# Value products ahead of the second half of the projections, and a reordered opening of an attention and feed-forward layer

## The edit

In each attention step the value products of head `m-2` move ahead of `fill(m, 1)`. On VectorE, the sum of the previous head's value products (`o_t`) moves ahead of `biased(1)`. On the DMA queue the load of the next projection weight moves ahead of the spill.

In the opening, 26 matmuls on zeros stand first on TensorE, with 4 and 2 more further on. The first token tile and the identity matrix come in one array, and GpSimd copies the identity out. The first weight quarter is loaded from ScalarE's queue, token tile 1 is loaded ahead of quarters 1 to 3. The products of token tiles 0 and 1 both go by quarters: tile 1 is transposed before tile 0 reaches its quarters 2 and 3, and tile 1's products with the high part of the weight stand ahead of most of tile 0's products with the low part. Two of tile 0's low products stand early. The two fills of ones move from VectorE to GpSimd, and GpSimd begins the projection weights after the last tile is normalized. The core of the diff:

```diff
@@ -50,6 +50,7 @@
 EARLY = 2
 RAW, GU_RING, WD_RING, H_RING = 6, 4, 8, 8
 LAG, LATE = 2, 8
+FIRST_WARM = (26, 4, 2)
 KEEP_WARM = (18, 2)
 EPS = 1e-5
 SCALE = HD ** -0.5
...
@@ -311,13 +313,11 @@
                                      qk_dram[s][b][:, part, :].rearrange("(h d) t -> d h t", d=HD)).then_inc(stacked[s][b], 16)
 
             for n in range(OH):
-                sp.dma_start(x_in[0][:, n * N:(n + 1) * N], x[0:P, n * N:(n + 1) * N]).then_inc(x0_loaded[n], 16)
-            sp.dma_start(ident[:], ident_in).then_inc(ident_loaded, 16)
-            load_wv(0, KC // 2 - 1)
+                sp.dma_start(x0_ident[:, n * N:n * N + (N, N + P)[n]], x0[:, n * N:n * N + (N, N + P)[n]]).then_inc(x0_loaded[n], 16)
             for t in range(1, TT):
-                sp.dma_start(x_in[t][:], x[t * P:(t + 1) * P, :]).then_inc(x_loaded[t - 1], 16)
+                sp.dma_start(x_in[t], x[t * P:(t + 1) * P, :]).then_inc(x_loaded[t - 1], 16)
                 if t == 1:
-                    load_wv(KC // 2 - 1, KC // 2)
+                    load_wv(1, KC // 2)
             for n in range(RING):
                 load_wqk(n)
             sp.dma_start(bias_qk[:], b_qk).then_inc(c_in, 16)
...
@@ -334,8 +334,8 @@
                 sp.dma_start(k_stack[b][3 * HD:3 * HD + 2, :, :].rearrange("p h t -> p (h t)").bitcast(F32),
                              k_rows_dram).then_inc(rows_k, 16)
             for item in range(PRE):
+                load_wqk(item + RING)
                 spill(item)
-                load_wqk(item + RING)
                 gather(item)
 
             for m in range(HEADS):
...
@@ -343,9 +343,9 @@
                 item = (m + QK_LEAD) // ITEM_STEPS - 1
                 turn = m > 0 and m % ITEM_STEPS == 0 and item < 2 * GROUPS
                 if turn:
-                    spill(item)
                     if item + RING < 2 * GROUPS:
                         load_wqk(item + RING)
+                    spill(item)
                 c = m - WO_FIRST
                 if 0 <= c < KC:
 
...
@@ -418,15 +418,17 @@
 
         @block.tensor
         def _(pe):
-            pe.wait_ge(ident_loaded, 16)
-
             def values(half, t, first, last, dst):
 
                 order = [(pair, c) for pair in range(PASSES) for c in range(KC)]
-                if half == 0 and t == 0:
+                if half == 0 and t < 2:
 
                     order = [(pair, 2 * k + e) for k in range(KC // 2) for pair in range(2) for e in range(2)]
                     order += [(2, 2 * k + e) for k in (0, 1, 3, 2) for e in range(2)]
+                if half == 0 and t == 0:
+
+                    lows = order[4 * KC // 2:]
+                    order = order[0:4] + lows[0:2] + order[4:16] + lows[2:]
                 for r in range(first, last):
                     pair, c = order[r]
                     if half == 0 and pair < 2 and c % 4 == 0:
...
@@ -476,13 +478,29 @@
                         tr.then_inc(x_tr, 1)
 
 
+            def first_warm(count):
+                for _ in range(count):
+                    nc.tensor.matmul(proj_bank[0][:, 0:QW], q_stack[1][:, 0, 0:P], q_stack[1][:, 0, :], start=True, stop=True)
+
+            pe.wait_ge(zeros_ready, 1)
+            first_warm(FIRST_WARM[0])
+            pe.wait_ge(ident_ready, 1)
             transpose_x(0)
-            for t in range(TT - 1):
-                wait(pe, v_lo_ready, t - 1)
-                cut = VP // 2 if t else VP - KC // 2
-                values(0, t, 0, cut, v1_banks[t % 2])
-                transpose_x(t + 1)
-                values(0, t, cut, VP, v1_banks[t % 2])
+            first_warm(FIRST_WARM[1])
+            values(0, 0, 0, 4, v1_banks[0])
+            first_warm(FIRST_WARM[2])
+            values(0, 0, 4, 10, v1_banks[0])
+            transpose_x(1)
+            values(0, 0, 10, 18, v1_banks[0])
+            values(0, 1, 0, 4 * KC // 2, v1_banks[1])
+            values(0, 0, 18, VP, v1_banks[0])
+            values(0, 1, 4 * KC // 2, VP - KC // 2, v1_banks[1])
+            transpose_x(2)
+            values(0, 1, VP - KC // 2, VP, v1_banks[1])
+            pe.wait_ge(v_lo_ready, 1)
+            values(0, 2, 0, VP // 2, v1_banks[0])
+            transpose_x(3)
+            values(0, 2, VP // 2, VP, v1_banks[0])
             pe.wait_ge(xt_hi_ready, 2 * TT)
             pe.wait_ge(xt_lo_ready, 2 * TT)
             queries_keys(0, 0, QK)
...
@@ -569,7 +587,6 @@
                             tr = nc.tensor.transpose(tr_bank[i][:, j * P:(j + 1) * P],
                                                      probs[(m - 1) % 2][:, START[i] + j * P:START[i] + (j + 1) * P], ident[:])
                         tr.then_inc(p_tr, 1)
-                fill(m, 1)
                 if 0 <= m - 2 < HEADS:
 
                     n = m - 2
...
@@ -590,6 +607,7 @@
                                                   pt[n % 2][:, blocks[0]:blocks[-1] + 1:step, :],
                                                   start=(kb == 0 and part == 0), stop=(kb == TT - 1 and part == 1))
                     mm.then_inc(av_done, 1)
+                fill(m, 1)
 
             def transpose_y(t):
                 if t == 0:
...
@@ -730,11 +748,19 @@
                 nc.scalar.activation(qk_f[s][:], proj_bank[s][:, 0:w], ACT.Identity, bias=bias_qk[:, col:col + 1],
                                      scale=-SCALE if s == 0 else 1.0).then_inc(qk_out, 1)
 
-            for k in range(KC // 2):
-                if k < 2:
-                    x_high(0, k)
-                split_wv(k)
-            for t in range(1, TT):
+            act.wait_ge(const_ready, 1)
+            nc.scalar.activation(sq_bias[:, 0:1], neg_half[:], ACT.Copy).then_inc(table_ready, 1)
+            nc.scalar.dma_start(wv_raw[:, 0:2, :], w_v[0, 0]).then_inc(wv_loaded[0], 16)
+            split_wv(0)
+            for k in range(2):
+                x_high(0, k)
+            split_wv(1)
+            split_wv(2)
+            x_high(1, 0)
+            split_wv(3)
+            x_high(1, 1)
+            values_high(0, 0)
+            for t in range(2, TT):
                 for k in range(2):
                     x_high(t, k)
                 values_high(0, t - 1)
...
@@ -943,26 +969,34 @@
                 nc.vector.tensor_scalar(x_mean[:, t:t + 1], mean_var[:, norm % STATS, 0:1], 1.0, None, ALU.mult).then_inc(x_mean_ready, 1)
 
             nc.vector.memset(neg_half[:], -0.5).then_inc(const_ready, 1)
-            norm = statistics(halves_of(x_in[0]), [(loaded, 16) for loaded in x0_loaded])
+            def input_stats(t):
+                return statistics(halves_of(x_in[t]), [(loaded, 16) for loaded in x0_loaded] if t == 0 else [(x_loaded[t - 1], 16), ()])
+
+            def low_half_x(t, k):
+                low_half(x_banks[t % 2], xt_hi, xt_lo, t, k, xt_hi_ready, xt_lo_ready)
+
+            norm = input_stats(0)
             normalize(x_in[0], x_in[0], norm, xn_ready)
             keep_mean(norm, 0)
-            nc.vector.memset(v_st[0][:, :, :, 2, :].bitcast(F32), 1.0).then_inc(ones_ready, 1)
-            for t in range(TT):
-
-                if t + 1 < TT and t > 0:
-                    norm = statistics(halves_of(x_in[t + 1]), [(x_loaded[t], 16), ()])
-                low_rows(x_banks[t % 2], xt_hi, xt_lo, t, xt_hi_ready, xt_lo_ready)
-                if t == 0:
-                    norm = statistics(halves_of(x_in[t + 1]), [(x_loaded[t], 16), ()])
-                if t + 1 < TT:
-                    normalize(x_in[t + 1], x_in[t + 1], norm, xn_ready)
-                if t + 1 == TT - 1:
-                    keep_mean(norm, 1)
-                if t == 0:
-                    low_wv(0, KC // 2 - 1)
-                    nc.vector.memset(v_st[1][:, :, :, 2, :].bitcast(F32), 1.0).then_inc(ones_ready, 1)
-                if t >= 1:
-                    values_low(0, t - 1)
+            low_half_x(0, 0)
+            norm = input_stats(1)
+            low_half_x(0, 1)
+            normalize(x_in[1], x_in[1], norm, xn_ready)
+            for k in range(2):
+                low_half_x(1, k)
+            low_wv(0, KC // 2 - 1)
+            norm = input_stats(2)
+            normalize(x_in[2], x_in[2], norm, xn_ready)
+            values_low(0, 0)
+            norm = input_stats(3)
+            for k in range(2):
+                low_half_x(2, k)
+            normalize(x_in[3], x_in[3], norm, xn_ready)
+            keep_mean(norm, 1)
+            values_low(0, 1)
+            for k in range(2):
+                low_half_x(3, k)
+            values_low(0, TT - 2)
             dve.wait_ge(c_in, 16 * 5)
             nc.vector.tensor_scalar(bias_qk[:, 0:GROUPS], bias_qk[:, 0:GROUPS], -SCALE, None, ALU.mult).then_inc(const_ready, 1)
             values_low(0, TT - 1)
...
@@ -1031,7 +1065,6 @@
                             accum_out=neg_max[:, m % 2, i:i + 1]).then_inc(max_ready, 1)
 
                 biased(0)
-                biased(1)
                 if 0 <= m - 3 < HEADS:
 
                     n = m - 3
...
@@ -1042,6 +1075,7 @@
```

(29 more changed lines are left out.)

## The computation

```python
x = x + _layernorm(_L0_attn_ref(_layernorm(x, axis=-1), w_qkv, b_qkv, w_out, b_out), axis=-1)
x = x + _layernorm(_L0_ffn_ref(_layernorm(x, axis=-1), w_gate, s_gate, w_up, s_up, w_down, s_down), axis=-1)

# attention
q, k, v = split(x @ w_qkv.T + b_qkv)
scores = q @ k.T / sqrt(hd) + slopes * positions
scores = where(causal, scores, -1e9)
out = softmax(scores) @ v @ w_out.T + b_out
# feed-forward
h = silu((x @ w_gate.T) * s_gate) * ((x @ w_up.T) * s_up)
out = (h @ w_down.T) * s_down
```

## The kernel as it stood

| what | value |
|---|---|
| time, median of 3 runs | 358.54 us (357.79 to 359.22) |
| profiled execution, its own time | 358.55 us |
| its span, from the first to the last instruction, slowest core | 356.8 us |
| spans of the 8 cores | 354.5 to 356.8 us |
| TensorE busy (matmul) | 332.8 us, 93% of the span |
| VectorE / ScalarE / GpSimd busy | 246.7 / 213.0 / 133.2 us |
| TensorE share of the chain that ended last | 76% |
| DMA, mean | 203 GB/s |

### Its profile

The page is one execution under the profiler, slowest core; times in us unless marked ns, Lnnn a source line. Parts: engine busy times, 40 slices in busy tenths (PEclk is TensorE's granted clock), DMA queues, the critical chain, the costliest instruction groups (busy, mean ns, idle before and its releaser), DMA issues.

```text
span 356.8 us, 6095 instructions; the slowest of 8 cores (354.5 to 356.8 us)
## 1 busy us (share of the span) xinstructions
PE 332.8 (93%) x2116; PEld 295.5 (83%) x2116; DVE 246.7 (69%) x457; ACT 213.0 (60%) x369; POOL 133.2 (37%) x117
## 2 busy tenths in 40 slices
PE   2799999999999999999978999899999999999991
PEld 1488888888898888898867787799999999999980
DVE  4486144546566756868787859899988686778555
ACT  2432154566465657777978957568877566576322
POOL 0649369725365552759867412400000000000002
PEclk9989999999999999999999999999999999999996
DMA  6993488939467283898989251999999999830003
GB/s 203 321 316 112 104 194 227 200 122 190 124 140 188 78 178 99 208 254 210 187 258 306 116 178 57 300 323 328 350 344 335 342 355 328 290 130 2 0 3 122
DMA packets 25276, 72.43 MB, mean 203 GB/s; under 512 B 3429, under 2 KB 8693, under 8 KB 22550
## 3 DMA queue, kind: packets, MB, share of 16 engines
q1 hardware_dynamic: 25242, 71.99, 68.1%
HBM read 64.64 MB, written 7.42 MB: 202 GB/s over the span
## 4 chain that ended last, share of the span: by engine, by line
PE 76%; DVE 8%; issue 7%; ACT 3%; DMA 3%; POOL 1%; SPq 1%; DVEq 0%; ACTq 0%; POOLq 0%
PE bank L635 23%; PE bank L464 17%; PE bank L440 12%; PE bank L672 10%; PE bank L588 5%; PE bank L569 4%; DMA wv_raw<-in_w_v 3%; PE bank L561 3%; DVE probs L1028 2%; ACT pt_hi L777 2%; DVE o_lo L1016 1%; PE bank L511 1%; DVE o_t L1043 1%; PE bank L473 1%; ACT probs L770 1%
## 5 line engine op out<-in xcount | busy, mean ns | idle before, releaser
L1217 POOL TENSOR_TENSOR rstd<-var_eps,neg_half 128x1 f32<-128x1 f32 x10 | 5.7, 573 | 145.3 <-DVE var_eps L899 129.9
L1053 DVE TENSOR_TENSOR pt_lo<-bank,pt_hi 128x256 fp32r<-128x256 f32 x64 | 35.5, 558 | 25.1 <-ACT pt_hi L777 23.8
L983 DVE TENSOR_REDUCE w_max<-gu_raw 128x1 f32<-128x1024 int32 (+1 forms) x44 | 51.9, 1184 | 0.0
L794 ACT ACTIVATE gu_hi<-gu_raw 128x1024 fp32r<-128x1024 int32 (+1 forms) x44 | 45.2, 1035 | 8.7 <-DMA gu_raw<-in_w_gu 8.6
L635 PE MATMUL bank<-yt_hi,gu_hi 128*128 128x256 f32 x344 | 48.2, 283 | 0.3 <-ACT yt_hi L806 0.3
L635 PE MATMUL bank<-yt_lo,gu_hi 128*128 128x256 f32 x344 | 48.3, 283 | 0.0
L635 PEld LDWEIGHTS bank<-yt_hi,gu_hi 128*128 128x128 f32 x344 | 45.4, 191 | 2.1 <-issue 0.6
L1028 DVE CUSTOM_DVE_ANT_0 probs<-bank,mask 128x256 f32<-128x256 f32 x64 | 33.0, 553 | 19.4 <-PE bank L561 19.4
L635 PEld LDWEIGHTS bank<-yt_lo,gu_hi 128*128 128x128 f32 x344 | 44.3, 192 | 0.0
L770 ACT ACTIVATE probs<-probs,neg_max 128x256 f32<-128x256 f32 x64 | 37.6, 613 | 9.2 <-DVE neg_max L1028 7.7
L1244 POOL TENSOR_TENSOR w_lo<-w_raw,w_hi 128x1024 fp32r<-128x1024 f32 x16 | 38.6, 2410 | 1.3
(11 more groups left out here) (108 smaller groups left out, 669.5 us busy)
## 6 DMA issues: line engine op xcount, KB each, us to landing
gu_raw<-in_w_gu SPq DMA_DIRECT2D x21, 1024.0 KB, 11.8
wd_raw<-in_w_down SPq DMA_DIRECT2D x22, 512.0 KB, 13.1
w_raw<-in_w_qk SPq DMA_DIRECT2D x16, 512.0 KB, 5.9
k_stack<-qk_dram SPq DMA_DIRECT2D x24, 256.0 KB, 7.3
wv_raw<-in_w_v SPq DMA_DIRECT2D x8, 512.0 KB, 11.7
qk_dram<-qk_parts SPq DMA_DIRECT2D x16, 256.0 KB, 3.0
wo_raw<-in_w_out SPq DMA_DIRECT2D x8, 512.0 KB, 6.8
q_stack<-qk_dram SPq DMA_DIRECT2D x24, 128.0 KB
```

The costliest lines, as they stand in the source:

```text
L794: nc.scalar.activation(gu_hi[j % GU_RING][at], gu_raw[n][at], ACT.Copy).then_inc(gu_hi_ready, 1)
L983: nc.vector.tensor_reduce(w_max[:, 3 * j + w:3 * j + w + 1], src, AX.XY if w < 2 else AX.X, ALU.max, apply_absolute_value=True).then_inc(s ...
```

## Measured

The edit cost 2.6% of the run time.

The changed kernel takes 367.81 us (median of 4 runs, 367.21 to 385.12) against 358.88 us for the one before on the same chip: a ratio of 1.0264, 95% interval 1.0232 to 1.0296. It is slower by 2.6%, where 355.2 us was forecast. The profiled spans of the slowest cores are 365.8 and 356.8 us. One execution of this kernel (385.12 us) and one of a kernel further down (393.95 us) ran with some cores at a much lower clock; the medians of the time include them, the ratios and intervals do not.

What follows compares the result with a forecast made beforehand. TensorE was taken to bound the kernel where the change acts, apart from the first 16.5 us; 358.5 us minus 3.3 from the opening, with steady and last steps at 0, gave 355.2 us, range 353.2 to 357.4.

Steps and rivals of the forecast that it cites:

- The opening, forecast at 3.3 us: Stretch from the last value-weight quarter's products to the first projections: 14.9 us instead of 18.2, saving 3.3 us.
- 58 products and two transposes: TensorE work left behind 16.5 us after the change: 58 x 0.2275 + 2 x 0.87 = 14.9 us.
- the products with the last weight quarter still begin at 16.5 us: Opening on TensorE: the start of the last value-weight quarter's products, 16.5 us, was claimed to stay after the change.
- the bytes ahead of it: Opening loads: as many bytes ahead of the last quarter as before, on queues busy at 318 GB/s.
- the mean clock of 0.86 from 9 to 20 us: Opening: a stretch at granted clock 0.86, after which the first eight products took 3.46 instead of 1.8 us.
- the last quarter did not set the pace: Opening: the first value weight's last quarter, landing at 15.36 us, was claimed to set the pace for the first 16.5 us.
- TensorE did not run without a gap: Opening: TensorE was claimed to run gapless from 16.50 us to the first projections at 34.68, 18.2 us.
- What follows on TensorE shifts as a whole: Behind the opening: all later TensorE work was claimed to move earlier together by the opening's 3.3 us.
- The new order is worth nothing in the steady steps: Steady attention steps: TensorE hardly waits there, so the new order was claimed to be worth nothing.
- I count these as 0: Last steps: earlier sum with less work to hide behind, and last projection ending later against its stack, counted as 0.
- the strongest way to end slower: Attention: value products wait every step for the previous head's sum, 7.6 us, ending at 362.8 us; slower by over 0.5%: 0.06.
- The sum now comes earlier on VectorE: Last attention steps: the summed value products come earlier on VectorE but have less work to hide behind; counted as 0.

## Review

### Why the prediction was wrong

The main cause of the slower time is the place of the value products on TensorE. They need the PSUM bank that the value products of the head before have filled, and it comes free only once ScalarE has copied a part out and VectorE has added the sum. In one steady step of the kernel before that took 1.7 us, from the last value product at 101.9 to the sum's end at 103.6 us. Before the change half a step's projections stood between the transposes and the value products and helped to cover that chain; now they stand behind the value products. With TensorE's old order alone put back, the ratio to the kernel before fell from 1.0264 to 1.0075, 1.9 of 2.6%, and the waits for the sum from 8.4 us to 0.8 (slowest core of each).

**The opening, forecast at 3.3 us, gave 0.7.** The content was right: 58 products and two transposes took 15.3 us on the slowest core against the 14.9 forecast. The step that failed is the start, that the products with the last weight quarter still begin at 16.5 us: they began at 18.1 us in the median of the cores, and at 20.1 on the slowest. The quarter itself landed when it was forecast to (15.36 us on the slowest core), as the bytes ahead of it were counted rightly. But in the new program its split on ScalarE stands behind that of token tile 1, and so behind the whole chain of transposes, and this chain was late. The first quarter, issued from ScalarE's queue at 0.90 us, moved beside tile 0, whose second piece took 7.8 us to land on the slowest core, and the first transposes began at 10.4 us (median of the cores) and not at 7.0. The Trainium skill says in DMA: Bandwidth & Descriptors, Issuing engines are not separate DMA queues, that transfers started from different engines run on the same 16 DMA engines and interleave. By that rule the quarter and tile 0 come in together, and the trace agrees: with the quarter put behind tile 0 on one queue the first transposes began at 7.8 us instead of 10.9 and the first projections 2.1 us earlier.

**Its size was also read from one core.** That core was not typical. It had its last quarter's products at half clock, from 16.8 to 20.4 us: the mean clock of 0.86 from 9 to 20 us was theirs, and not that of a stretch ahead of them. On six of the eight cores the clock was 1.00 there, and TensorE waited 0.3 to 1.0 us for the low part of the weight from GpSimd, so that the last quarter did not set the pace and TensorE did not run without a gap. The chain that ended last on core 0 of the kernel before reads:

```profile
17.59 3.29 POOL wv_lo L1237
...
20.93 3.47 PE bank L440 x14
```

From the last quarter's products to the first projections it was 17.5 us in the median, not 18.2, and with the change 15.1: the saving is 2.4 us and not 3.3, of which the late start took 1.6. With the quarter behind tile 0 and the rest of the change undone, so with the opening alone, the last quarter's products began at 17.0 us (median) and took 15.1 us to the first projections, and the kernel 356.09 us, a ratio of 0.9933: 2.4 us faster, with an interval of 1.5 to 3.4 us that just holds the forecast 3.3. The first projections themselves came 1.9 us earlier (32.1 against 34.0).

**"What follows on TensorE shifts as a whole" failed where the queue order had changed.** The first scores need the keys' way through DRAM. With the next weight's load of 512 KB ahead of the spill and the opening 2 us earlier, the low parts of the keys went out at 43.25 and their gather at 49.30 us on one core; the first scores waited 2.7 us. With the spill ahead again the ratio went from 0.9993 to 0.9933. In the changed kernel's own profile this cost nothing on any core. But three kernels that differ from it only behind the first scores lost 1 to 2 us there on nine of their 24 cores, so it can cost in the changed kernel's other executions too. Why some cores are hit is open.

**"The new order is worth nothing in the steady steps" failed by 1.9 us.** The prediction looked at the value products' own wait and not at what they had covered: the turnaround of the PSUM bank in which the second half's values are made. At each of three token tiles TensorE now waits for it. With the new order in the first 16 steps only, this stretch took 65.8 us against 63.9.

**"I count these as 0" in the last steps failed by 6.0 us, and is the largest miss.** The prediction saw that the sum had less work to hide behind and put no price on it, though it named this as the strongest way to end slower, at 362.8 us with assumed waits in every step. The mechanism was that one; the waits fell otherwise. There was none for the sum before head 16, where scores, a half of the projections and transposes still covered the chain, and seven or eight behind 150 us, up to 2.6 us long. From head 16 on a step has the queries' and keys' products or the output projection left, no longer the values, so there is least cover. The longest wait came with VectorE's `o_lo`, which took 2.62 us beside a GpSimd subtraction of 2.35 us, and 0.48 us in five other places (1.79 in a sixth). The kernel before had a long one too, of 2.29 us, ahead of the longest of its four waits for the sum, 1.1 us. The Trainium skill says in SBUF — State Buffer, Who interferes with whom, that VectorE and GpSimd share one pair of ports, an exclusive lock, and that a VectorE instruction with two inputs in SBUF contends with a GpSimd instruction that reads SBUF. Both instructions here are of that kind, and the overlap in the trace agrees with it. Where `o_lo` met less of the subtraction it was shorter and so was the wait: 0.94 us and a wait of 0.77 in the same step of the kernel before, 0.73 us and 0.34 with VectorE's order alone put back. No run moved that GpSimd instruction by itself.

**The clock has a part in it.** From head 16 to the last value product the granted clock was 1.00 on every core of the kernel before, and 0.98 on six and 0.96 on two cores of the changed one. Over 77 us that is about 1.5 and 3.1 us (an estimate: 0.02 and 0.04 of the stretch); the waits take most of the rest, as TensorE was idle for 8.7 us in this stretch and for 4.3 before. The two cores with the lower clock are the slowest. It also bears on why the two orders together cost no more than TensorE's alone: with VectorE's old order under TensorE's new one TensorE was idle for 10.2 us, but the clock stayed at 1.00.

**VectorE's order was not priced at all.** "The sum now comes earlier on VectorE" was true; what was missed is that `biased(1)`, and with it the exponentials and the low parts, now stand behind an instruction that waits for ScalarE. With TensorE's old order and this one, ScalarE waited 10.8 us for the row maxima from 135 to 228 us; with VectorE's old order as well, 4.4 us (core 0 of both). In the same pair it cost 2.4 us from head 16 on (73.1 against 70.7) and 0.8% of the time (1.0074 against 0.9993). With TensorE's new order it cost nothing (1.0264 with it, 1.0267 without), so the two costs don't add up.

Open: whether the clock would have held with shorter waits in otherwise the same kernel, and what makes the gather of the keys late on some cores only.

### What to carry to other kernels

Before work is moved behind an instruction that waits for another engine, ask what that work was covering: here independent products helped to hide a chain over ScalarE and VectorE of 1.7 us, and a bank's turnaround, neither of which showed as a wait in the steady steps while they were hidden. A profile with no waits in a stretch says that the present order covers its latencies, not that the order there doesn't matter. When a load moves to another queue or forward in one, look at everything that is in flight with it, and at the round trips that start behind it; and read a stretch's length on all cores, not only on the slowest.

### What the runs showed of the hardware

- Warm-up did not last over a long gap: 26 matmuls kept TensorE busy from 1.09 to 6.90 us, then it idled 4.6 us, and the first transposes took 1.94 us for eight, as without warm-up, at a mean granted clock of 0.69 from 9 to 20 us (0.69 to 0.84 on the eight cores). Where the gap was at most 1.9 us, with the first quarter behind tile 0 (the kernel of 356.09 us), the same eight took 1.1 us on seven of the eight cores. Without any warm-up, in the kernel before, six of the eight cores ran the stretch from 9 to 20 us at 1.00.
- An idle stretch of 2.6 us in the middle of the attention was followed by a granted clock of 0.57 to 0.64 over the next 4 us on five cores; on the other three it stayed at 1.00 there. In the kernel with TensorE's new and VectorE's old order, whose waits there were shorter (1.7 us the longest), it stayed at 1.00 from head 16 to the last value product on all eight.
- A `SCALAR_TENSOR_TENSOR` of 128x256 on VectorE took 0.48 us in five places and 2.62 us beside a GpSimd subtraction, the latter on every core of the changed kernel.
- Order on the one DMA queue is worth microseconds: with a 512 KB load ahead of the spill the gather came 4.8 us behind it (median of the cores, up to 6.1), with the load behind the spill 3.0 us (up to 3.5), and the time fell by 0.6%.
